# Scaling layer 3's exponentials on GpSimd, with all engines' steps woven anew

**Trace summary.** The page is one execution under the profiler, slowest core; times in us unless marked ns, Lnnn a source line. Parts: engine busy times, 40 slices in busy tenths (PEclk is TensorE's granted clock), DMA queues, the critical chain, the costliest instruction groups (busy, mean ns, idle before and its releaser), DMA issues.

```text
span 220.0 us, 5550 instructions; the slowest of 8 cores (218.5 to 220.0 us)
## 1 busy us (share of the span) xinstructions
PE 207.9 (94%) x2147; PEld 178.5 (81%) x2147; DVE 131.3 (60%) x299; ACT 122.3 (56%) x278; POOL 100.6 (46%) x95
## 2 busy tenths in 40 slices
PE   7799999999999999999999999999979999997995
PEld 6467776878888898888788899989877999886994
DVE  2549289774797597468535667575517666855400
ACT  2411615346142459459595687686765767763830
POOL 3334264750100468674565464539691745243600
PEclk9999999999999999999999999999999999999999
DMA  4993955514548535815232323463453052140201
GB/s 114 268 300 92 308 214 150 112 10 114 119 106 242 206 112 128 201 42 194 95 95 98 98 87 108 121 145 104 164 191 101 0 191 99 21 172 5 98 0 48
DMA packets 11194, 27.92 MB, mean 127 GB/s; under 512 B 2432, under 2 KB 5392, under 8 KB 10912
## 3 DMA queue, kind: packets, MB, share of 16 engines
q1 hardware_dynamic: 11024, 27.04, 42.1%
q0 software_dynamic: 144, 0.52, 0.8%
HBM read 27.28 MB, written 0.28 MB: 125 GB/s over the span
## 4 chain that ended last, share of the span: by engine, by line
PE 65%; DVE 12%; ACT 9%; DMA 5%; issue 4%; DVEq 2%; POOL 1%; SPq 0%; ACTq 0%
PE ps L461 60%; DMA second_area<-in_ctx 3%; DVE first_area L1311 2%; PE ps L914 2%; ACT v_hi L1093 2%; DMA raw<-in_qow 2%; ACT probs L1079 2%; ACT second_area L1093 2%; ACT spread L1203 1%; PE ps L471 1%; DVEq L1306 1%; DVE v_lo L1487 1%; ACT second_area L1183 1%; DVE c_lo L1540 1%; DVE st L1242 1%
## 5 line engine op out<-in xcount | busy, mean ns | idle before, releaser
L1632 POOL TENSOR_TENSOR w_lo<-raw,w_hi 128x512 fp32r<-128x512 f32 x54 | 70.9, 1331 | 58.0 <-ACT w_hi L1217 55.6
L1217 ACT CAST w_hi<-raw 128x512 fp32r<-128x512 f32 x54 | 32.3, 628 | 6.4 <-PE ps L461 3.4
L461 PE MATMUL ps<-first_area 128*128 128x256 f32 (+5 forms) x108 | 21.3, 370 | 0.8 <-DVE first_area L1255 0.8
L1551 POOL TENSOR_TENSOR rs<-mv,minus_half 128x1 f32<-128x1 f32 x14 | 7.8, 559 | 28.8 <-DVE mv L1246 24.1
L461 PEld LDWEIGHTS ps<-first_area 128*128 128x128 f32 (+4 forms) x108 | 15.8, 184 | 5.3 <-issue 2.6
L1540 DVE SCALAR_TENSOR_TENSOR c_lo<-ps,consts_sb,spread 128x256 fp32r<-128x256 f32 x32 | 14.0, 479 | 9.7 <-ACT spread L1203 9.5
L1155 ACT COPY kT<-ps 128x512 f32<-128x512 f32 x16 | 9.4, 584 | 13.0 <-PE ps L461 13.0
L1183 ACT ACTIVATE second_area<-ps,consts_sb 128x256 f32<-128x256 f32 x32 | 13.4, 472 | 5.3 <-PE ps L461 5.3
L1203 ACT ACTIVATE spread<-ps,consts_sb 128x256 fp32r<-128x256 f32 x32 | 13.4, 473 | 5.2 <-PE ps L461 5.0
L461 PE MATMUL ps<-v_hi,w_hi 128*128 128x256 f32 x80 | 14.1, 297 | 1.0 <-ACT second_area L1183 1.0
L461 PE MATMUL ps<-ctxT,kv_ring 128*128 128x256 f32 x56 | 14.3, 387 | 0.0
(11 more groups left out here) (185 smaller groups left out, 462.5 us busy)
## 6 DMA issues: line engine op xcount, KB each, us to landing
raw<-in_qow SPq DMA_DIRECT2D x16, 512.0 KB, 3.8
raw<-in_kvw SPq DMA_DIRECT2D x9, 512.0 KB, 4.2
kv_ring<-in_kvw SPq DMA_DIRECT2D x7, 512.0 KB, 4.4
vb<-value_biases SPq DMA_DIRECT2D x16, 128.0 KB, 4.6
raw<-in_fc SPq DMA_DIRECT2D x4, 512.0 KB, 3.6
second_area<-in_sq SPq DMA_DIRECT2D x1, 1024.0 KB, 11.5
first_area<-in_sq SPq DMA_DIRECT2D x1, 1024.0 KB, 13.5
consts_sb<-in_consts SPq DMA_DIRECT2D x1, 834.0 KB, 7.5
```

Source lines behind the costliest of these rows:

```text
L461: return pe.matmul(out, lhsT, rhs, start=start, stop=stop, **kw)
L1217: act.copy(w_hi[half][:, n % SPLIT_RING], raw_half(n, half)).then_inc(s[f"hi_made_{half}"], 1)
L1551: gp.tensor_tensor(rs[:, n, j:j + 1], mv[:, n, j, 1:2], minus_half[:, 0:1], ALU.pow).then_inc(rs_made[n][j], 1)
L1632: gp.tensor_tensor(w_lo[half][:, n % SPLIT_RING], raw_half(n, half), w_hi[half][:, n % SPLIT_RING].bitcast(F32), ALU.subtract)\
```

**Starting point.**

| | before |
|---|---|
| median of 3 runs | 223.88 us (223.59 to 397.22) |
| time of the profiled execution | 221.82 us |
| its span on the profiled core | 220.0 us |
| TensorE busy | 207.9 us, 94% of the span |
| VectorE busy | 131.3 us, 60% |
| ScalarE busy | 122.3 us, 56% |
| GpSimd busy | 100.6 us, 46% |

**Reference program.**

```python
def _cross_attention(q_in, kv_in, wq, bq, wk, bk, wv, bv, wo, bo, bias_k, bias_v):
    ...
    kh = jnp.concatenate([kh, jnp.broadcast_to(bias_k, (b, 1, H, K))], axis=1)   # 64 keys and one extra
    vh = jnp.concatenate([vh, jnp.broadcast_to(bias_v, (b, 1, H, K))], axis=1)
    logits = jnp.einsum('bqhk,bthk->bhqt', qh, kh) / scale
    weights = jax.nn.softmax(logits, axis=-1)
    ctx = jnp.einsum('bhqt,bthk->bqhk', weights, vh).reshape(b, q_len, H * K)
    return ctx @ wo + bo

def _forward(x, ...):
    x = x + _cross_attention(_layer_norm(x, ...), xf_1, ...)
    x = x + _cross_attention(_layer_norm(x, ...), xf_2, ...)
    h = _layer_norm(x, ...)
    return x + jax.nn.gelu(h @ w_fc1 + b_fc1, approximate=False) @ w_fc2 + b_fc2
```

**Patch.** The scaling of the exponentials leaves VectorE's part `p` for a new part `p` of GpSimd. VectorE's ends with the reciprocal, which signals `inverse_made`; GpSimd waits for that signal, multiplies, and signals `probs_made`. The wait for the turned probabilities (the buffer `probs3` is free) goes with the multiplication, and VectorE's sums wait for `probs_made` two pairs back. All four `TAKE` strings are new; the parts other than `p` are not edited.

```diff
 TAKE = {
     "tensor":
-        "aaaaakaaaaakkaaaaeararikrkkrerkkrreerekrkkrkrkskskkfhkfkhkkfkkhkffhfhhfkhfhbbkkkkkkkkkkkkkbkkbkkbkbb"
-        "bkfhkkkkkkfkhfhkkkkkkkfkhfhkkkkfkkhkkkqkkqlkqlpqvlpovlqpovlqpovlqpovlpqvolpvopkvookkkkkfkkhkkkqkqlql"
-        "pqvloplvqpovlqpovpqlvqlpolvpovopvoolfhlllllllllllll",
+        "aaaaakaaaaakaaaaarkkrekrkikrarerrkreerekrkrkrkskskkfhkfhkkkfkhkfhfhhfkfhfhbbkkkkkkkkkkbkkbkkbkbbbkfkhk"
+        "kkkkfkhfhkkkkkkkfkhkfhkkkkkfkkhkkkkqkklqkklpqkvlqpolvqpovlqpovlpqvlqpovlpovopkvookkkkkfhkkkqkkqlqlk"
+        "plvqpolvqpovlqpolvqpolvpqvlpovopvoolfhlllllllllllll",
     "scalar":
-        "aaaaaakaaaeieiaiskeekassskkfhkefhfhefhwwkxwkbxkbxbbbwxbwkwfxhkwxfhwxfhxkkfhwxwqwqlqxplvwpqlvxwqlpxvwp"
-        "lqvxwkqlpvpxlqvxplvwwpxvxxwkfhwxwqxqwlqplvqwlpwxvqplxvlwpqxvpwqlkqvlpxvpwlvxpxvxfhwllll",
+        "aaaakaaaaaieiaaaekeksessskfhkheffehfhwkwkbwxxxbkbbbbkxwwfhxwkfhkxfwhxwkfhxkwqxwlqwlpqxwvqkpxlvlqpwxvl"
+        "wpqvxpwqlvlpqxvwplxvpxvwxxwkfhwxwqqlqwxplvlwqpkxlvwpqxvlqwpvxlpqwvlpqvpxlvxpxvxwfhwllll",
     "vector":
-        "aaaaeaaaaeaarrrrrrrkrrrrrkrrrrarsksfhkffhkhffhfhhfhkbbkbbkbbbkfhfhfkhfhkfhkfhfhklllplpvlplvpvlpklvpv"
-        "lpvlpvvlfhfhkllpllpvlplvplvpvklplvplvpvvlfhfhllll",
+        "aaaaeaaaaaearrkrrrrrrrrrarrrrrksksfhfhfkhfhfkhhfhfbbkbbkbbbkfhfhfkhfhkfhkfhfhklkllplpkvlplvplvpvlpl"
+        "vplvpvvlfhfhklllplplvplvplvplvkplvpvlpvvlfhfhllll",
     "gpsimd":
-        "akkedaaarrrrrrerrrsswexwxxwwxwbbwxwxxwllxwxwwxwxwxwxwxxwwxxllwxwxwxwwwxxwxwxxwllxwx",
+        "akkedaararrrrrerrrssewxxwwxxbbwxwxwxllwwxwxwpwpwxpxpwxpwxwppxpwxxwxllwwxwxpwpxpwxwpxwppwpxpxxllwxwx",
 }
...
                 for m in range(ALL_PAIRS):
                     yield f"weights {m}"
                     ve.wait_ge(s["exp_made"], m + 1)
                     if m >= 2:
-                        ve.wait_ge(s["probs_turned"], m - 1)
+                        ve.wait_ge(s["probs_made"], m - 1)
                     ve.tensor_reduce(r3[:, m % 2, 1, :], e3[:, m % 2], AX, ALU.add)
                     ve.drain()
-                    ve.reciprocal(r3[:, m % 2, 2, :], r3[:, m % 2, 1, :])
-                    ve.drain()
-                    ve.tensor_tensor(probs3[:, m % 2], e3[:, m % 2, :, 0:L],
-                                     r3[:, m % 2, 2, :].unsqueeze(2).broadcast_to([P, 2 * J, L]), ALU.mult).then_inc(s["probs_made"], 1)
+                    ve.reciprocal(r3[:, m % 2, 2, :], r3[:, m % 2, 1, :]).then_inc(s["inverse_made"], 1)
...
+            def part_p():
+
+                for m in range(ALL_PAIRS):
+                    yield f"weights {m}"
+                    gp.wait_ge(s["inverse_made"], m + 1)
+                    if m >= 2:
+                        gp.wait_ge(s["probs_turned"], m - 1)
+                    gp.tensor_tensor(probs3[:, m % 2], e3[:, m % 2, :, 0:L],
+                                     r3[:, m % 2, 2, :].unsqueeze(2).broadcast_to([P, 2 * J, L]), ALU.mult).then_inc(s["probs_made"], 1)
```

More of the change, by code:

```diff
@@ L85 @@
     "tensor":
-        "aaaaakaaaaakkaaaaeararikrkkrerkkrreerekrkkrkrkskskkfhkfkhkkfkkhkffhfhhfkhfhbbkkkkkkkkkkkkkbkkbkkbkbb"
-        "bkfhkkkkkkfkhfhkkkkkkkfkhfhkkkkfkkhkkkqkkqlkqlpqvlpovlqpovlqpovlqpovlpqvolpvopkvookkkkkfkkhkkkqkqlql"
-        "pqvloplvqpovlqpovpqlvqlpolvpovopvoolfhlllllllllllll",
+        "aaaaakaaaaakaaaaarkkrekrkikrarerrkreerekrkrkskskkfhkfhkkkfkhkfhfhhfkfhfhbbkkkkkkkkkkbkkbkkbkbbbkfkhk"
+        "kkkkfkhfhkkkkkkkfkhkfhkkkkkfkkhkkkkqkklkqkklpqkvlqpolvqpovlqpovlpqvlqpovlpovopkvookkkkkfhkkkqkkqlqlk"
+        "plvqpolvqpovlqpolvqpolvpqvlpovopvoolfhlllllllllllll",
     "scalar":
-        "aaaaaakaaaeieaiskeekassskkfhkefhfhefhwwkxwkbxkbxbbbwxbwkwfxhkwxfhwxfhxkkfhwxwqwqlqxplvwpqlvxwqlpxvwp"
-        "lqvxwkqlpvpxlqvxplvwwpxvxxwkfhwxwqxqwlqplvqwlpwxvqplxvlwpqxvpwqlkqvlpxvpwlvxpxvxfhwllll",
+        "aaaakaaaaaieiaaekeksessskfhkheffehfhwkwkbwxxxbkbbbbkxwwfhxwkfhkxfwhxwkfhxkwqxwlqwlpqxwvqkpxlvlqpwxvl"
+        "wpqvxpwqlvlpqxvwplxvpxvwxxwkfhwxwqqlqwxplvlwqpkxlvwpqxvlqwpvxlpqwvlpqvpxlvxpxvxwfhwllll",
     "vector":
-        "aaaaeaaaaeaarrrrrrrkrrrrrkrrrrarsksfhkffhkhffhfhhfhkbbkbbkbbbkfhfhfkhfhkfhkfhfhklllplpvlplvpvlpklvpv"
-        "lpvlpvvlfhfhkllpllpvlplvplvpvklplvplvpvvlfhfhllll",
+        "aaaaeaaaaaearrrkrrrrrrrrrarrrrrksksfhfhfkhfhfkhhfhfbbkbbkbbbkfhfhfkhfhkfhkfhfhklkllplpkvlplvplvpvlpl"
+        "vplvpvvlfhfhklllplplvplvplvplvkplvpvlpvvlfhfhllll",
     "gpsimd":
-        "akkedaaarrrrrrerrrsswexwxxwwxwbbwxwxxwllxwxwwxwxwxwxwxxwwxxllwxwxwxwwwxxwxwxxwllxwx",
+        "akkedaararrrrrerrrssewxxwwxxbbwxwxwxllwwxwxwpwpwxpxpwxpwxwppxpwxxwxllwwxwxpwpxpwxwpxwppwpxpxxllwxwx",
 }
@@ L374, in program @@
         s = {n: sem(n) for n in """vb_made kbias_made k_made k_read v_made v_read
-            q_made q_read scores_made less_made exp_made probs_made probs_turned pT_read ctx_made ctx_hi_made ctx_lo_made
+            q_made q_read scores_made less_made exp_made inverse_made probs_made probs_turned pT_read ctx_made ctx_hi_made ctx_lo_made
             hi_made_0 hi_made_1 lo_made_0 lo_made_1 out_made end_made_0 rest_added
@@ L1646, in _ @@
             gp.nop(nofuse=True).then_inc(ready, 1)
-            weave("gpsimd", {"a": part_a, "d": part_d, "r": part_r, "s": part_s, "e": part_e, "b": part_b, "k": part_k, "l": part_l, "w": part_w, "x": part_x})
+            weave("gpsimd", {"a": part_a, "d": part_d, "r": part_r, "s": part_s, "e": part_e, "b": part_b, "k": part_k, "l": part_l, "p": part_p, "w": part_w, "x": part_x})
 def _halves(v):
```

**Effect.** Slower: a run takes 1.0% more time than it did.

| | before | after |
|---|---|---|
| median | 223.88 us (7 runs, 6 of them 223.55 to 224.29) | 226.01 us (225.3 to 227.1, 7 runs) |
| ratio of the two | | 1.0102, 95% interval 1.0077 to 1.0126 |
| span of the profiled core | 220.0 us | 225.3 us (cores 220.5 to 225.3) |
| TensorE busy | 207.9 us | 211.7 us |
| VectorE / GpSimd busy | 131.3 / 100.6 us | 125.3 / 108.7 us |

A forecast was written before the change was run, and what follows sets the result against it. The prediction took TensorE to bound the attention pairs, with no change inside them. It summed 223.9 + 1.4 (exposed scalings) - 1.7 (gaps returned) to about 223.6 us, range 220.8 to 226.8 us.

The forecast's parts named there:

- TensorE bounds the attention pairs: Inside the attentions: TensorE is busy 14.95 and 15.00 of 15 us, so no change is expected there.
- the 6.8 us taken from VectorE: Attention pairs: 16 scalings of 425 ns leave VectorE, for which nobody waits long; worth nothing there.
- 16 scalings on GpSimd at 0.65 to 0.75 us: GpSimd in the attentions: estimated from half a 1.33 us low part; some 11 us in all, well within its idle time.
- A scaling comes 0.35 us later, at worst 1.65 us: Attention pairs: 0.35 us with the hop between engines, up to 1.3 us more behind a low part.
- the 1.8 us of slack: A settled pair: scaling ends at 130.87 us, TensorE loads at 132.70 us; holds 0.35 us and, just, 1.65 us.
- The slower way that I named: Most attention pairs: queueing makes TensorE miss the slack by some 0.4 us, 16 times, 6 us; 230 us; over 2% slower 0.06.
- The new placing may return 1 to 2 us: Attention starts and ends and earlier layers: relieved VectorE and newly placed key and value products return 1 to 2 us of gaps.
- Four exposed scalings at 0.35 us: Two starts and two ends of an attention, where the chain runs through the softmax: later scalings add 1.4 us.

**Why the prediction was wrong.**

The prediction said 223.6 us, no change, and 226.01 us was measured: inside its range of 220.8 to 226.8 us, but 1.0% slower, clear of noise. The step that failed is that GpSimd's idle time holds the scalings and that so nothing changes inside the attentions.

The main cause of the measured outcome: in the second attention GpSimd's low parts of the weights come later, the three tiles for raw weights come free later, and ScalarE waits for loads. With a fourth tile for raw weights alone, the ratio to the kernel before fell from 1.0139 to 1.0051, and the second attention went from 46.6 to 47.8 us, scattered over the cores, to 45.9 to 46.0 us on all. Two halves of the change bring this delay. The new order alone, with the scaling left on VectorE, moved the first load of the MLP's weights by 5.9 us, and ScalarE didn't yet wait for it; the scalings on GpSimd, which stand between the low parts, moved it by 2.1 us or more, and then ScalarE waited for it 0.95 to 1.6 us on every core.

The new order alone took 225.57 us, ratio 1.0145: it loses as much as the whole change, at other places (47.1 instead of 45.3 us in the first attention, 46.6 instead of 45.9 us in the second). So the move of the scaling doesn't add to the total (ratio 1.0139 with it, within the interval); it exchanges one loss for another. With the late tiles and two smaller causes (both below) undone together, the ratio was 1.0002 (0.9979 to 1.0025).

- "TensorE bounds the attention pairs, so the 6.8 us taken from VectorE are worth nothing there." Right for what was gained: VectorE's busy time fell by 6.0 us, and no stage of the attentions became shorter.
- "16 scalings on GpSimd at 0.65 to 0.75 us are well within its idle time." The size was near (0.61 us), the conclusion was the step that failed. Idle time of an engine that works in a fixed order isn't free: GpSimd stands for VectorE's reciprocal at a scaling, 2.0 to 2.6 us in three places late in the second attention, with low parts behind it. I priced only the reader of the scaling, TensorE's turn, and not the readers of what stands behind it: the load that needs the low part's tile, and ScalarE, which has the last context behind its wait for that load.
- "A scaling comes 0.35 us later, at worst 1.65 us; the 1.8 us of slack at the turn hold both; inside the attentions no change." Both sizes were off. A scaling came 0.19 us later in most pairs and up to 2.1 us at worst. And 1.8 us was the largest slack of the 16 pairs: in the others TensorE loaded the scaled values 0.05 to 1.8 us after they were made. In the changed kernel no turn waited all the same, with all four orders new. With the move alone in the old order of the other engines, the scalings spread evenly, TensorE waited for the scaling ten times, 12.7 us in all, and the kernel took 241.3 us, ratio 1.0859. The slower way that I named, scalings and low parts queueing behind each other, was thus real, and larger than the 6 us that I gave it; the new order has it no longer at the turns, and has it at the loads.
- "The new placing may return 1 to 2 us." Up to the channel attention it did return 0.7 us (99.12 to 98.46 us once the cost named next is undone), and the first attention gives back as much (45.3 to 45.8 us, and 46.0 us with all three causes undone); TensorE's order has three steps of key and value products fewer ahead of the first queries. And it cost something that I hadn't in the sum. A low part begins while VectorE scales the channel attention's exponentials: before, 0.02 us after VectorE's last scaling had begun, and the low part was 0.16 us longer; after, 0.01 us ahead of it, and this 0.35 us instruction of VectorE takes 1.41 us. Holding that low part back made this part 1 us shorter. In the time of the slowest core no sure part of it showed (ratio 1.0133 against 1.0139). The Trainium skill, SBUF — State Buffer, section "Who interferes with whom", has the rule: VectorE's `tensor_scalar` can take the port pair that it shares with GpSimd, and whoever comes first keeps it for the whole instruction. By that rule the trace agrees: it is the later of the two that is long, both ways round, and the long scaling ends at 103.17 us, just behind the low part, which ends at 103.02 us.
- "Four exposed scalings at 0.35 us add 1.4 us at the starts and ends." Not seen as such. The last stretch did grow, by 0.4 us, from something else: VectorE lost 32 instructions, and a pause of 0.4 us, which was seen only at certain of its instructions, a multiple of 128 apart, moved from a wait in the second attention to the statistics of the last layer norm. TensorE's gap there went from 0.52 to 0.89 us, and on about half of the cores TensorE then worked at half clock (1.2 instead of 2.4 GHz) for 3.4 us, 1.05 us more. With seven small writes ahead of it (and the two other causes undone) the pause fell into a wait and the stretch was 22.8 us instead of 23.0 to 24.1 us. With the gap filled by three more idle products instead, none of 24 cores lost the clock.

At full clock and in the middle of the cores the changed kernel lost 0.3 us up to the channel attention, 0.5 us in the first attention, 1.3 us in the second and 0.4 us at the end (a second profile of it, whose end stretch is 23.0 us where the clock stayed), 2.5 us by these medians; half clock came on top for about half of the cores, and the slowest of eight counts. Three things stay open: what VectorE's longer scalings in the new order cost by themselves, how the two smaller causes share what the fourth tile leaves, and why the first attention stays 0.7 us longer with all three undone.

**What to carry to other kernels.**

Before work is moved to an engine with idle time, look at what stands behind it in that engine's order, and at which buffers that work frees: the wait can come out two engines and one load away, while the direct reader has slack. Where the cores all keep a stage within 0.1 us and then scatter by 1 us, look for a wait for loads: here a tile more for the loads brought the 0.1 us back. When instructions are taken out of a stream or moved, look at the timeline where the chain has no slack for an instruction that suddenly takes a multiple of its length or starts 0.4 us late for no reason that the profile shows: here both were matters of placing, a wait undid the one and seven small writes moved the other.

**What the runs showed of the hardware.**

- VectorE paused 0.4 us ahead of instructions 59, 187, 315 or 443 of its stream as the trace counts them, whatever work stood there; the pause shows as "issue". Where the engine waits anyway it is hidden, and at 187 after the change only 0.06 us of idle time shows. The Trainium skill, Runtime: NRT & Kernel Launch, section "Instruction fetch mechanics", says that instructions are fetched in blocks and that crossing one is mostly hidden. The even distance fits blocks and so does the shift by seven writes, but the trace's distance is 128 and the page's block 256, and here it isn't hidden: on the chain it cost 0.4 us. That the pause is a fetch isn't shown.
- Before that last layer norm TensorE works on idle products and then has two gaps. With gaps of 0.52 and 0.71 us few cores fell to half clock (11 of 304 cores in the runs of the kernel before that stood beside the experiments had any loss of clock); with 0.88 and 0.71 us it was 15 of 32; with the first at about 0.2 us, none of 24. The same gap decides differently from core to core.
- A VectorE scaling with two inputs in on-chip memory took up to 1185 ns beside GpSimd's low parts in the new order. In the old one all 16 took 424 to 427 ns on six cores; on the two others one of the 16 took 1335 and 1458 ns.
- Of a VectorE scaling with one input in on-chip memory and a GpSimd low part that begin within 0.02 us of each other, the later one is long, on all eight cores: 1.41 instead of 0.35 us for the scaling, 1.46 instead of 1.30 us for the low part.
- Seven empty instructions written on VectorE left the place of the pause unchanged; seven one-column writes moved it by seven.
